# The last cross attention's softmax in two steps of four heads, with new call orders on four engines

### What is the reference?

```python
def reference(x, ctx_1024, mask, ...):
    # causal attention: 16 heads of 64, 8 key/value groups, plus W_out and bias
    x = _layernorm(x + _L0_attn_ref(x, W_Q, W_K, W_V, W_out, b_out))
    # cross attention to at most 5 allowed rows out of 77 context rows, 8 heads of 64
    x = _layernorm(x + _L0_xattn_ref(x, ctx_1024, ln_w, ln_b, Wq, Wkv, Wout, mask, 5))
    # gated feed-forward, 256 -> 768 -> 256, weights are integers / 127
    x = _layernorm(x + _L0_ffn_ref(x, w_gate, w_up, w_down))
    return x

# inside the cross attention, per token and head:
    sim = jnp.einsum('bthd,btkhd->bthk', qh, kh)
    sim = sim + jnp.where(valid, 0.0, -10000.0)[:, :, None, :]
    attn = jax.nn.softmax(sim, axis=-1)
    attn = attn * valid[:, :, None, :]
    out = jnp.einsum('bthk,btkhd->bthd', attn, vh)
```

### What does the change do?

It has two parts. First, the softmax of the last batch's first 128 tokens runs in two steps of four heads (`c` is 0 or 1) on VectorE, GpSimd and ScalarE, and a transpose of four heads waits for its own step alone. Second, the call lists of TensorE, ScalarE, VectorE and GpSimd, and the tables that count them, are in another order in all batches. The list of bank fills turns to five banks at item 73 instead of 75. The work of each list is otherwise as before.

```diff
-SPARE_FROM = 75
+SPARE_FROM = 73
...
+        def heads_of(c):
+            return slice(0, XH) if c is None else slice(c * XH // T, (c + 1) * XH // T)
...
-        def half_done(done, done_by_pool, batch, t):
+        def half_done(done, done_by_pool, batch, t, c):
             if pool_has(batch, t):
-                return done_by_pool.sem, done_by_pool.at(0, 1)
+                return done_by_pool.sem, done_by_pool.at(0, c + 1)
...
-                def context_exps(t):
+                def context_exps(t, c=None):
...
+                    heads = heads_of(c)
+                    act.wait_ge(*half_done(sx_shifted, sx_shifted_by_pool, r, t, c))
+                    act.activation(SX[:, t, heads, :], SX[:, t, heads, :], ACT.Exp)
+                    act.activation(pmax[:, t, 2, heads], pmax[:, t, 1, heads], ACT.Exp).then_inc(sx_exp.sem, 1)
...
-                    read_by_self(it, f"oSIM{t}0", f"oSIM{t}1")
-                    top, rest = pmax[:, t, 0, :], pmax[:, t, 1, :]
-                    dve.tensor_reduce(top, SX[:, t, :, :], AX_X, ALU.max).then_inc(sx_step.next(), 1)
+                    heads = heads_of(c)
+                    read_by_self(it, *(f"oSIM{t}{n}" for n in range(T) if c is None or n == c))
+                    top, rest = pmax[:, t, 0, heads], pmax[:, t, 1, heads]
+                    dve.tensor_reduce(top, SX[:, t, heads, :], AX_X, ALU.max).then_inc(sx_step.next(), 1)
...
-                def context_divided(t):
-                    pool.wait_ge(sx_den.sem, sx_den.at(0, 1))
-                    pool.tensor_tensor(SX[:, t, :, :], SX[:, t, :, :],
-                                       den[:, t, 0, :].unsqueeze(2).broadcast_to([P, XH, V]),
+                def context_divided(t, c):
+                    heads = heads_of(c)
+                    pool.wait_ge(sx_den.sem, sx_den.at(0, c + 1))
+                    pool.tensor_tensor(SX[:, t, heads, :], SX[:, t, heads, :],
+                                       den[:, t, 0, heads].unsqueeze(2).broadcast_to([P, XH // T, V]),
                                        ALU.mult).then_inc(px_ready_by_pool.sem, 1)
```

The end of TensorE's list:

```diff
+                t4.fill("oSIM00")
                 t4.fill("oSIM01")
-                t4.fill("oSIM00")
+                t4.fill("fT3")
                 t3.warm(4, 10)
-                t4.fill("fT3")
                 t4.fill("oXV")
+                t4.fill("fFFN0", low)
                 t4.fill("fFFN1", low)
                 t3.warm(4, 1)
-                t4.fill("fFFN0", low)
+                t4.fill("oT200")
                 t4.fill("fFFN2", low)
-                t3.warm(4, 16)
                 t4.fill("oT201")
-                t4.fill("oT200")
                 t4.fill("fFFN3", low)
                 t4.fill("fFFN4", low)
...
                 t5.begin("fDOWN0", 2, low)
+                t3.warm(4, 16)
+                t5.more("fDOWN0", 4, low)
                 t5.begin("fDOWN1", 2, low)
-                t5.more("fDOWN0", 4, low)
                 t5.more("fDOWN0", 5, low)
```

The end of VectorE's list, and one stretch of the reordered ones in the middle:

```diff
-            t4.x1()
             t4.x2()
+            t4.fill("oSIM00")
+            t4.fill("oSIM10")
+            t4.context_shift(0, 0)
             t4.fill("oSIM01")
             t4.fill("oSIM11")
-            t4.fill("oSIM00")
-            t4.fill("oSIM10")
-            t4.context_shift(0)
+            t4.context_shift(0, 1)
             t4.fill("fT3")
             t4.context_shift(1)
-            t4.context_probs(0)
+            t4.context_probs(0, 0)
             t4.fill("fFFN0")
+            t4.context_probs(0, 1)
             t4.fill("fFFN1")
             t4.context_probs(1)
...
             t4.fill("fFFN4")
+            t4.x1()
             t4.fill("oXPV0")
```

```diff
+            t0.values("a", 0)
+            t0.values("a", 1)
             t0.transposed("a", 2)
-            t0.scores(3)
-            t0.values("a", 1)
+            t0.fill("nQ0")
             t0.transposed("a", 3)
+            t0.fill("nK0")
+            t1.fill("aK1")
+            t0.transposed("a", 4)
             t0.values("a", 2)
             t0.values("a", 3)
```

More of the change, by code:

```diff
@@ L963, in _ @@
             t1.fill("oOUT0")
-            t1.transposed("a", 2)
+            t1.fill("nK0")
             t1.values("a", 0)
             t1.values("a", 1)
+            t1.transposed("a", 2)
+            t1.fill("nQ0")
+            t1.fill("oXV")
             t1.scores(3)
             t1.transposed("a", 3)
-            t1.fill("oXV")
-            t1.fill("nQ0")
-            t1.fill("nK0")
+            t1.fill("oT10")
+            t1.fill("oT11")
             t1.values("a", 2)
             t1.values("a", 3)
-            t1.fill("oT10")
-            t1.fill("oT11")
-            t2.scores(0)
             t1.transposed("a", 4)
             t2.fill("aQ1")
+            t1.fill("oXQ0")
+            t2.scores(0)
+            t1.fill("oSIM00")
             t1.transposed("a", 5)
             t1.fill("oXQ1")
-            t1.fill("oXQ0")
             t1.values("a", 4)
             t1.values("a", 5)
+            t1.fill("oSIM01")
             t2.transposed("o", 6)
-            t1.fill("oSIM00")
+            t2.fill("aK1")
+            t2.fill("aQ2")
+            t2.fill("aQ3")
+            t2.transposed("o", 7)
+            t2.fill("aV1")
             t2.scores(1)
[L987 to L990, removed]
             t2.values("o", 6)
@@ L1026, in _ @@
             t1.fill("oEXACT")
-            t2.transposed("a", 5)
-            def from_ffn_on(low):
[L1030 to L1034, removed]
+            t2.values("a", 4)
+            t2.values("a", 5)
+            t2.fill("oSIM00")
+            t3.transposed("o", 6)
+            t2.fill("fT3")
+            t3.fill("aQ1")
+            def from_ffn_on(low):
                 t2.fill("fFFN0", low)
@@ L1354, in _ @@
             split_high(4)
+            t0.exps(0, 0)
+            t0.fill("aK1")
+            split_high(5)
+            t0.fill("aQ1")
             t0.exps(0, 1)
-            t0.fill("aK1")
-            t0.exps(0, 0)
-            t0.fill("aQ1")
-            split_high(5)
+            t0.exps(1, 0)
+            t0.exps(1, 1)
+            split_high(6)
+            t0.fill("aQ3")
+            t0.exps(2, 0)
             t0.fill("aQ2")
-            t0.exps(1, 0)
-            t1.split_context()
-            t0.exps(1, 1)
             t0.probs_out("a", 0, 0)
             t0.probs_out("a", 0, 1)
-            t0.fill("aXK")
-            split_high(6)
-            t0.fill("aV1")
-            t0.exps(2, 0)
-            t0.exps(2, 1)
-            t0.fill("aV0")
-            split_high(8)
-            t0.exps(3, 0)
-            split_high(7)
-            t0.probs_out("a", 1, 1)
-            t0.probs_out("a", 1, 0)
-            t0.fill("aQ3")
-            t0.exps(3, 1)
+            t0.fill("aV1")
+            t0.exps(3, 1)
+            t0.exps(2, 1)
+            t0.exps(3, 0)
+            t0.fill("aV0")
+            t0.exps(4, 1)
+            t0.probs_out("a", 1, 1)
+            t0.split_x()
+            split_high(8)
+            t0.probs_out("a", 1, 0)
+            t0.fill("aXK")
+            t0.exps(5, 0)
+            t0.exps(4, 0)
             t0.probs_out("a", 2, 1)
@@ L1401, in _ @@
             t1.fill("aQ1")
+            split_high(10)
+            t0.exps(7, 0)
+            t0.exps(7, 1)
+            t1.probs_out("o", 6, 1)
+            t1.fill("aQ2")
+            t1.probs_out("o", 6, 0)
+            t1.exps(1, 0)
+            t1.exps(0, 0)
             t1.exps(0, 1)
+            t0.z_high_out("a", 2)
+            t1.split_context()
+            t1.fill("aQ3")
             t1.exps(1, 1)
-            t1.exps(0, 0)
-            t0.exps(7, 1)
-            t1.fill("aQ2")
-            t0.z_high_out("a", 2)
-            t1.probs_out("o", 6, 1)
-            t1.probs_out("o", 6, 0)
-            t1.fill("aK1")
-            split_high(11)
             t1.probs_out("o", 7, 1)
             t1.probs_out("o", 7, 0)
-            t1.fill("aQ3")
-            t1.exps(1, 0)
-            t1.exps(3, 1)
-            t1.z_high_out("o", 3)
+            split_high(11)
             t1.fill("aV1")
@@ L1420, in _ @@
             t1.probs_out("a", 0, 1)
-            split_high(10)
+            t1.z_high_out("o", 3)
+            t1.split_x()
+            t1.probs_out("a", 1, 0)
+            t1.exps(3, 0)
+            t1.fill("aV0")
             t1.exps(2, 0)
-            t1.split_x()
-            t1.fill("aV0")
+            t1.exps(3, 1)
+            t1.probs_out("a", 1, 1)
             t1.exps(2, 1)
+            t1.exps(4, 1)
             split_high(13)
-            t1.probs_out("a", 1, 0)
-            t1.probs_out("a", 1, 1)
-            t1.exps(3, 0)
+            t1.fill("nK0")
             split_high(12)
@@ L1445, in _ @@
             t1.exps(5, 1)
+            t1.exps(5, 0)
+            t1.nx_high_out()
+            split_high(15)
+            t2.fill("aQ1")
+            t1.fill("oXQ0")
             t1.z_high_out("a", 1)
             t1.probs_out("a", 4, 0)
-            t1.fill("oT11")
             t1.probs_out("a", 4, 1)
```

(230 more changed lines are left out.)

374 lines of the change are left out of this document (158 added, 216 removed), and 74 rows, old and new, of tables (EXPS, GEN_ITEMS, MASKED).

### What did one profiled run look like?

The page is one execution under the profiler, slowest core; times in us unless marked ns, Lnnn a source line. Parts: engine busy times, 40 slices in busy tenths (PEclk is TensorE's granted clock), DMA queues, the critical chain, the costliest instruction groups (busy, mean ns, idle before and its releaser), DMA issues.

```text
span 256.9 us, 6133 instructions; the slowest of 8 cores (255.0 to 256.9 us)
## 1 busy us (share of the span) xinstructions
PE 245.1 (95%) x2090; PEld 219.3 (85%) x2090; DVE 209.2 (81%) x745; ACT 185.5 (72%) x530; POOL 47.3 (18%) x72
## 2 busy tenths in 40 slices
PE   8999989999999999999999999999999999989990
PEld 8887778979789988999888898899899989979880
DVE  3496589787679899977989999877869978987882
ACT  3699999989999979975758886763686254265370
POOL 2000010226200000062000111411253221154240
PEclk9999999999999999999999999999999999999998
DMA  6997507300025100002000000010100010000011
GB/s 141 321 253 130 166 9 168 106 1 4 1 63 135 48 0 1 3 3 54 0 3 4 0 0 4 0 43 0 54 4 0 3 42 3 0 3 1 3 43 43
DMA packets 5648, 11.93 MB, mean 46 GB/s; under 512 B 752, under 2 KB 1904, under 8 KB 5616
## 3 DMA queue, kind: packets, MB, share of 16 engines
q1 hardware_dynamic: 5616, 11.51, 16.6%
HBM read 10.46 MB, written 1.05 MB: 45 GB/s over the span
## 4 chain that ended last, share of the span: by engine, by line
PE 76%; DVE 9%; ACT 8%; issue 3%; POOL 2%; POOLq 0%; DVEq 0%; ACTq 0%
PE gen L611 14%; PE gen L628 14%; PE s_ps L628 11%; PE s_ps L850 8%; PE z_ps L897 6%; PE pt_ps L874 3%; ACT SM L1275 3%; PE z_ps L899 2%; PE pt_ps L875 2%; PE pt_ps L879 2%; PE gen L798 2%; PE gen L784 2%; PE gen L794 2%; PE pt_ps L916 2%; ACT PT L1167 1%
## 5 line engine op out<-in xcount | busy, mean ns | idle before, releaser
L1275 ACT ACTIVATE SM<-SM,least 128x128 f32<-128x128 f32 (+1 forms) x128 | 56.8, 453 | 2.0 <-DVE least L1871 1.9
L1871 DVE CUSTOM_DVE_ANT_0 SM<-s_ps,causal 128x128 f32<-128x128 f32 (+1 forms) x128 | 38.1, 352 | 7.6 <-PE pt_ps L879 2.8
L1885 DVE TENSOR_SCALAR SM<-SM,total 128x256 f32<-128x256 f32 (+1 forms) x128 | 33.7, 326 | 1.1
L1167 ACT ACTIVATE PT<-pt_ps 128x512 f32<-128x512 f32 (+1 forms) x64 | 28.6, 486 | 1.5 <-PE pt_ps L875 1.2
L1275 ACT ACTIVATION_READ_ACCUMULATOR SM<-SM,least 128x1 f32 x128 | 25.4, 198 | 0.0
L850 PE MATMUL s_ps<-KT,QT 64*128 64x256 f32 (+1 forms) x256 | 25.3, 337 | 0.0
L2309 POOL TENSOR_TENSOR H_lo<-gated,H_hi 128x256 fp32r<-128x256 f32 x18 | 13.3, 745 | 51.9 <-ACT H_hi L1167 51.9
L897 PE MATMUL z_ps<-PT,Vt 128*64 128x256 f32 x128 | 21.0, 398 | 1.2 <-DVE Z_lo L1894 1.2
L850 PEld LDWEIGHTS s_ps<-KT,QT 64*128 64x128 f32 x256 | 18.1, 187 | 3.2 <-issue 1.8
L1167 ACT ACTIVATE Z_hi<-z_ps 128x512 fp32r<-128x512 f32 x16 | 9.5, 594 | 12.5 <-PE s_ps L628 5.4
L2365 POOL TENSOR_TENSOR xTs_lo<-xT_in,xTs_hi 128x512 fp32r<-128x512 f32 x3 | 3.9, 1286 | 73.6 <-ACT xTs_hi L1167 73.6
(11 more groups left out here) (302 smaller groups left out, 763.2 us busy)
## 6 DMA issues: line engine op xcount, KB each, us to landing
xT_in<-in_xT SPq DMA_DIRECT2D x4, 256.0 KB, 5.4
x_in<-in_x SPq DMA_DIRECT2D x4, 256.0 KB, 4.2
out<-rows SPq DMA_DIRECT2D x3, 256.0 KB, 2.1
SX<-in_wq SPq DMA_DIRECT2D x1, 512.0 KB, 7.7
rows<-in_wv SPq DMA_DIRECT2D x1, 512.0 KB, 8.5
xwk<-in_xwkv SPq DMA_DIRECT2D x1, 512.0 KB, 9.8
QX<-in_xwkv SPq DMA_DIRECT2D x1, 512.0 KB, 8.4
QP<-in_xwq SPq DMA_DIRECT2D x1, 512.0 KB, 5.1
```

The costliest lines, as they stand in the source:

```text
L1167: return act.activation(o, i, ACT.Copy)
L1275: ins = act.activation(part, part, ACT.Exp, scale=-1.0, bias=least[:, i % 4, n:n + 1], accum_out=total[:, i % 4, n:n + 1])
L1871: ins = dve.tensor_tensor_reduce(SM[:, i % 4, at:at + keys], s_ps[bank][:, col:col + keys], causal[:, S - keys:S], -SCALE, -3 * NEG, ALU.a ...
L1885: ins = dve.tensor_scalar(part, part, total[:, i % 4, n:n + 1], None, ALU.mult)
```

### How long did it take before?

| | |
|---|---|
| median of three runs | 258.6 us (258.34 to 258.8) |
| the profiled execution's own time | 258.73 us |
| span of the slowest core (core 5) | 256.9 us |
| spans of the cores | 255.0 to 256.9 us |
| busy: TensorE, VectorE, ScalarE, GpSimd | 245.1, 209.2, 185.5, 47.3 us |
| mean granted clock of TensorE | 0.993 to 0.999 |

### Did it help?

The edit cost 4.2% of the run time.

The changed kernel takes 269.29 us (median of 10 runs, 268.19 to 271.52), the kernel before 258.61 us (10 runs, 258.17 to 259.44). The ratio is 1.0422, with a 95% interval of 1.0388 to 1.0457. The profiled execution took 268.5 us. Its cores, which all do the same work, spread from 258.5 us to 266.6 us; before they lay between 255.0 and 256.9 us. Some executions of every kernel are slow because the cores of a die show a lower clock; the ratios leave them out and the medians keep them, so that a ratio is not quite the quotient of two medians.

What follows compares the result with a forecast made beforehand. TensorE was taken to bound the kernel nearly everywhere, busy 245.1 of 256.9 us. From 258.6, minus 1.0 (division wait), minus 0.5 (filler products), plus 0.4 (VectorE's extra instructions) gave 257.5 us, 8 times in 10 between 255.6 and 259.7 us.

Steps and rivals of the forecast that it cites:

- The two steps remove TensorE's 1.0 us wait for GpSimd's division: Last batch's first softmax, from 220 us on: first half out about 0.6 us earlier at subtraction and division; 1.0 us gained.
- The filler products move to where TensorE waits anyway, 0.5 us: Pair ahead of the first transposes moves behind the last down product's start, at 248 to 252 us; up to 0.5 us gained.
- VectorE's extra instructions take back 0.3 to 0.5 us: Around the last batch's softmax: about 1 us of extra instructions can delay the following gating, costing 0.3 to 0.5 us.
- Between 12 and 40 us a few tenths either way: Early stretch, TensorE idle 1.2 us and ScalarE busy 27.2 of 28 us: small shifts may give or take a few tenths.
- In the full stretch the order can only lose, if a releaser comes late: From 40 to 200 us, TensorE idle only 0.5 us: the new order can win little and lose if a releaser is late.
- the strongest way to the other side: Full stretch or 12 to 40 us: VectorE or ScalarE late, two or three waits, 259.8 us; chance of slower 0.25.

Runs made afterwards that it cites:

- the last stage alone: The kernel before, with the two-step softmax and every list's new order only from the end of the third turn's cross attention on: 260.22 us, ratio 1.0045.
- the earlier load: The changed kernel with the split of the cross attention's query weight moved earlier on ScalarE and VectorE, so the mask's load is issued sooner: 267.69 us, ratio 1.0317.

### Why was the prediction wrong?

The main cause of the 10.7 us is the new order in the first 80 us, not the two-step softmax. Two meetings do it. The step in which VectorE turns the second turn's mask into a bias (the mask step) runs while GpSimd works through four long instructions in a row, and takes 5.6 to 7.5 us instead of 1.84. TensorE then waits 1.0 to 4.0 us for VectorE, and on the four of eight cores where it waits 2.1 us or more its granted clock falls from full to half. And ScalarE, in whose list the split of the next x has moved forward, stands up to 4.3 us for its load. With the mask step placed later alone the kernel took 265.8 us; with two calls of ScalarE (the first query product's copy, and the split of the next x) put back towards their old places alone 266.5 us; with both 262.0 us, against 269.3 us for the change and 258.6 us before.

- **"The two steps remove TensorE's 1.0 us wait for GpSimd's division."** Wrong. The wait grew to 1.6 us, and the time rose: with the two steps alone, all orders as before, the kernel took 260.0 us against 258.9 us, a ratio of 1.0048 (1.0029 to 1.0067). The failed step is the assumption that GpSimd's two instructions of 1.22 us set the time. They take 0.70 us for half the data, not 0.6, and GpSimd waits 2.5 and 3.7 us for VectorE before them. VectorE has the chain, and the split doubles its instructions there: the maximum of four heads takes 0.47 us against 0.78 for eight, and the small instructions behind it cost 0.23 us whatever their width (0.40 us each for two that met GpSimd's piece). In the old order the first half came 0.13 us sooner and the second 0.9 us later, and TensorE's transposes began with the second half. In the new order the first half does come sooner, by 0.5 us, but the second half and the other tokens come 0.7 and 0.5 us later, and the last stage alone in this form took 260.2 us against 258.9.
- **"The filler products move to where TensorE waits anyway, 0.5 us."** This gain could not come. A pair of filler products takes 0.6 us, about as was assumed, but it stood right ahead of the wait for the division: filler until 225.3 us, then 1.05 us of idle time, then the transposes (core 7 before). Time freed ahead of a wait only makes the wait longer. In the new order one pair less and one product of 0.9 us less stand ahead of the first transposes, so TensorE waited 1.6 us although the first half was out sooner.
- **"VectorE's extra instructions take back 0.3 to 0.5 us."** Right in kind, too small: two steps cost 1.1 us in the old order. VectorE was busy 3.8 of 4 us there, a number that the prediction quoted.
- **"Between 12 and 40 us a few tenths either way."** Off by ten times. VectorE writes the low half of the attention's result Z 16 times, and these serve as marks here. By the second, at 41.0 to 41.5 us before, the cores are 0.4 to 6.3 us late. ScalarE was busy 27.2 of 28 us there; the row shows a list without slack, and a call that waits for a load in such a list delays all behind it.
- **"In the full stretch the order can only lose, if a releaser comes late."** This is what happened, and it was named as the strongest way to the other side, at a quarter of the chances. Its time, 259.8 us, came from the waits in the profile before, 0.6 to 1.2 us each. What was missing are two multipliers. One is the clock: between VectorE's second and eighth low half of Z the cores needed 59.1 to 59.2 us before, 58.3 to 58.5 us with the long step and the clock kept, and 61.1 to 64.0 us with the clock fallen. So a step of 5.6 us alone costs nothing there; one of 6.5 to 7.5 us, with the fall of the clock, costs 2.6 to 5.7 us. The other is that the slowest of eight cores is timed. A wait for a load differs from core to core, so what counts is its longest.

That the mask's late load was the root was the first theory, and it holds only in part. With the load issued at 42 instead of 52 us VectorE didn't wait for it, and the step still lasted 5.6 to 6.7 us, but the clock fell there on one core instead of four. The kernel took 267.7 us (1.0317, 1.0216 to 1.0418), with another loss at the start that came with this edit.

The orders of GpSimd and of ScalarE's two weight splits, which bring GpSimd's long instructions together, weren't put back. That they make the meeting possible is read from the traces, not run. About 2 us of the loss stay after the three moves and the last stage's 1.3 us. By the cores' timelines most of them lie ahead of 45 us, where the second low half of Z still comes 1.0 to 3.6 us late; no run separates them.

### What carries over to other kernels?

- When call lists change order, look at what each moved call waits for, a load or another engine's instruction, and at who stands behind it in its list. A list that is 97% busy has no room for a wait of 3 us, and on eight cores the longest of eight such waits is timed.
- Keep short VectorE steps on which TensorE depends away from runs of long GpSimd instructions. In the trace such a meeting shows as an instruction ten times its usual length that ends with GpSimd's; its line's minimum and maximum side by side find it at once.
- Time taken out ahead of a wait comes back as a longer wait. Look at what stands behind the spot before it is counted as a gain.
- Halving an instruction pays only on the engine that holds the chain. Where the small instructions around it have a fixed cost, the halves of one chain take more than the whole.

### What did the runs show of the hardware?

VectorE's instruction on 2 elements a row (0.16 to 0.17 us) stretched to 1.68 to 2.25 us when a GpSimd instruction ran beside it. On the cores where two of the step's instructions met GpSimd's it took 5.6 us, on those where three met, 6.5 to 7.6 us.

The clock went with this one us. In the three profiles with the step in this place and the full clock around it (the change, the earlier load, and ScalarE's calls put back), the granted clock at 60 to 72 us fell on 11 of 13 cores with a step over 6 us, where TensorE waited 2.0 to 4.0 us for VectorE, and on none of 11 cores with 5.6 us, where it waited 1.0 to 1.1 us. On 10 of the 13 VectorE had waited 0.3 to 1.8 us for the mask's load, and on none of the 11.

The granted clock also read 0.81 in stretches in which TensorE was busy all the time: in parts of 12 to 32 us on two chips, and until about 180 us on one chip, where the kernel before took 279.1 us instead of 258.6. The Trainium skill, in "TensorE: Matmul & The Clock Gate", section "Seeing it yourself", describes a peak-current limit that takes a whole die to 13/16 of the clock (0.8125) once three of its cores run dense matmuls, and holds it while the load lasts. The figure fits the rows. The rest fits only in part: in the profiles of the kernel before and after the change all eight cores kept a clock of 1.00 in those stretches, the clock elsewhere came back to 1.00 while TensorE was still full (4.00 of 4 us at 24 to 28 us), and on the chip of 279.1 us two cores of a die kept 1.00 while the other two read 0.81. A time is to be compared only with the kernel before on the same chip.
